# VectorE's order, the move of f, the normalization of x1 and the last gates in a window and row attention kernel

### What does this kernel compute?

```python
x = x + window_attention(_gn(x))    # windows 8 x 8, shifted by 4, 2 heads of 32; softmax over 64 keys
x = x + row_attention(_gn(x))

# _gn: 32 groups of 2 channels, mean and variance over all rows and columns of an image
# row_attention, for each image row of 64 positions:
f = jnp.einsum('bhwc,ck->bhwk', x, Wf) + bf          # k = 8
g = jnp.einsum('bhwc,ck->bhwk', x, Wg) + bg
h = jnp.einsum('bhwc,co->bhwo', x, Wh) + bh          # o = 64
attn = jax.nn.sigmoid(jnp.einsum('bhik,bhjk->bhij', f, g))
out = jnp.einsum('bhij,bhjo->bhio', attn, h)
```

### What was edited?

VectorE normalizes o ahead of adding the residual, and the input's statistics come after it, four of them in turn 0. The move of f, two masked operations of ScalarE, becomes one of VectorE, with f's halves in another order in memory; ScalarE still moves g, after f. GpSimd makes all of x1n, which has four buffers. The root is queued ahead of the score shift, and TensorE's moment matmul stands behind the first transpose of scores. y_out has four buffers. The last chunk's gate scores stand ahead of the transpose of the last but one residual.

```diff
+    X1N_BUFS = 4
+    Y_BUFS = 4
+        X_STATISTICS = {0: (ROWS, ROWS + 1, ROWS + 2, ROWS + 4), 1: (ROWS + 3, ROWS + 5), 2: (ROWS + 6,), 3: (ROWS + 7,)}
...
# GpSimd
+            def normalize_x1(i):
+
+                pair = i // ROWS
+                pool.wait_ge(shift_made, PAIRS + pair + 1)
+                if i >= X1N_BUFS:
+                    pool.wait_ge(h_done, i - X1N_BUFS + 1)
+                pool.tensor_scalar(x1n[i % X1N_BUFS][:, :].rearrange("p (s r x) -> p s r x", s=2, x=W),
+                                   chunk(image, i).rearrange("p (r s x) -> p s r x", s=2, x=W), rstd[1][:, pair:pair + 1],
+                                   shift[1][:, pair:pair + 1], ALU.mult, ALU.add).then_inc(x1n_ready, 1)
...
+                if i in (GN_X, GN_X1):
+                    n, p = (0, 1) if i == GN_X else (1, 0)
+                    inverse_root(n, p)
+                    make_shift(n, p)
+                elif i > GN_X1:
+                    normalize_x1(i - GN_X1 - 1)
                 for half in range(2):
                     shift_scores(i + 1, half)
-                if i == GN_X:
-                    inverse_root(0, 1)
-                    make_shift(1)
-                elif i == GN_X1:
-                    inverse_root(1, 0)
-            inverse_root(1, 1)
+            for i in range(2, CHUNKS):
+                if i == ROWS:
+                    inverse_root(1, 1)
+                    make_shift(1, 1)
+                normalize_x1(i)
...
# TensorE
-                if i in (GN_X, GN_X1):
-                    pe.wait_ge(o_ready, 2 * i - 1)
-                    group_moments(*((0, 1) if i == GN_X else (1, 0)))
                 queries_keys(i + 2)
                 if 0 < i < LOADS:
                     pe.wait_ge(o_ready, 2 * i - 1)
                     transpose_x(CHUNKS - LOADS + i)
                 if i:
                     transpose_scores(i, 0)
+                if i in (GN_X, GN_X1):
+                    pe.wait_ge(o_ready, 2 * i - 1)
+                    group_moments(*((0, 1) if i == GN_X else (1, 0)))
                 scores(i + 1)
...
+                if i == CHUNKS - 2:
+                    pe.wait_ge(gate_ready, i + 1)
+                    gate_scores(i + 1)
                 transpose_residual(i)
                 gate_values(i)
-                if i + 1 < CHUNKS:
+                if i < CHUNKS - 2:
                     gate_scores(i + 1)
...
# ScalarE
+            def move_g(i):
+
+                act.wait_ge(f_moved, i + 1)
                 rows = fg_bank(i)[:, 0:T // 2].rearrange("k (s q i) -> k s q i", s=2, q=2)
-                for b in range(2):
-                    act.activation(f_bd[u][:, :, :, b], rows, ACT.Identity, bias=bias_f_bd[:, b:b + 1],
-                                   scale=batch_mask[:, b:b + 1]).then_inc(fg_moved, 1)
...
             exponentials(i, 1)
             move_o(i - 1)
             act.wait_ge(g_cleared, UNROLL)
-            act.wait_ge(f_bias_made, 2)
-            move_fg(0)
+            move_g(0)
             i = CHUNKS - 1
             exponentials(i, 0)
...
# VectorE
+            def move_f(i):
+
+                dve.wait_ge(fg_done, i + 1)
+                if i >= 2:
+                    dve.wait_ge(gate_done, i - 1)
+                rows = fg_bank(i)[:, 0:T // 2].unsqueeze(1).to_broadcast([P, 2, T // 2])
+                dve.scalar_tensor_tensor(out=f_bd[i % 2][:].rearrange("k b s q i -> k b (s q i)"), in0=rows, scalar=bias_fg[:, :],
+                                         in1=batch_mask[:, :].unsqueeze(2).to_broadcast([P, 2, T // 2]), op0=ALU.add,
+                                         op1=ALU.mult).then_inc(f_moved, 1)
...
-                if i == GN_X1 + 1:
-                    dve.wait_ge(gn_rooted, PAIRS + 1)
-                    normalize_x1(0)
-                    normalize_x1(1)
                 add_bias(i + 1, 0)
                 add_bias(i + 1, 1)
                 find_max(i + 1, 0)
                 find_max(i + 1, 1)
...
-                if i < LOADS:
-                    x_statistics(CHUNKS - LOADS + i)
+                normalize_o(i, 0)
+                if i:
+                    if i == 1:
+                        dve.wait_ge(params_out, PARAMS_OUT)
+                    add_residual(i - 1)
+                for n in X_STATISTICS.get(i, ()):
+                    x_statistics(n)
                 if i in (GN_X - 1, GN_X1 - 1):
                     group_moments(*((0, 1) if i == GN_X - 1 else (1, 0)))
-                if i:
-                    add_residual(i - 1)
-                normalize_o(i, 0)
...
             i = CHUNKS - 1
             normalize_o(i - 1, 1)
+            dve.wait_ge(params_row, PARAMS_ROW)
+            dve.wait_ge(mask_made, 1)
+            move_f(0)
             x1_statistics(i - 2)
             normalize_o(i, 0)
+            move_f(1)
             add_residual(i - 1)
-            x1_statistics(i - 1)
             normalize_o(i, 1)
             move_h(0)
-            normalize_x1(2)
+            x1_statistics(i - 1)
+            move_f(2)
             add_residual(i)
             x1_statistics(i)
             group_moments(1, 1)
             for i in range(CHUNKS):
                 if i + 1 < CHUNKS:
                     move_h(i + 1)
-                if i + 3 < CHUNKS:
-                    if i + 3 == ROWS:
-                        dve.wait_ge(gn_rooted, 2 * PAIRS)
-                    normalize_x1(i + 3)
+                if 0 < i < CHUNKS - 2:
+                    move_f(i + 2)
                 finish(i)
```

More of the change, by code:

```diff
@@ L56, in shifted_window_then_row_attention @@
     SHARED = 4
-    FG_PARTS = 4
     XN_PARTS = 3
@@ L63, in shifted_window_then_row_attention @@
     V_BUFS = 3
+    X1N_BUFS = 4
+    Y_BUFS = 4
+    G_PARTS = 2
     assert 2 * C == P and T == 512 and HEADS * Q == P and K <= KP and CHUNKS % UNROLL == 0 and ROWS % UNROLL == 0
@@ L118, in shifted_window_then_row_attention @@
         batch_mask = sb("batch_mask", [P, 2])
-        bias_f_bd = sb("bias_f_bd", [P, 2])
         bias_h = sb("bias_h", [P, C])
@@ L141, in shifted_window_then_row_attention @@
         root_var, root_err = sb("root_var", [P, 1]), sb("root_err", [P, 1])
-        shift = sb("shift", [P, PAIRS])
+        shift = [sb(f"shift{n}", [P, PAIRS]) for n in range(2)]
         x_in = [sb(f"x_in{n}", [P, RP, 2, C]) for n in range(SLOTS)]
@@ L157, in shifted_window_then_row_attention @@
         o_t = [sb(f"o_t{u}", [P, 2, HT]) for u in range(2)]
-        x1n = [sb(f"x1n{u}", [P, T]) for u in range(2)]
+        x1n = [sb(f"x1n{u}", [P, T]) for u in range(X1N_BUFS)]
         f_bd = [sb(f"f_bd{u}", [P, 2, 2, 2, W]) for u in range(2)]
@@ L165, in shifted_window_then_row_attention @@
         gate_t = [sb(f"gate_t{u}", [P, 2, 2, 2, W]) for u in range(2)]
-        y_out = [sb(f"y_out{u}", [P, RP, 2, C]) for u in range(2)]
+        y_out = [sb(f"y_out{u}", [P, RP, 2, C]) for u in range(Y_BUFS)]
         qk_bank = ps("qk_bank", [P, 2, 512])
@@ L204, in shifted_window_then_row_attention @@
         batch_set = sem("batch_set")
-        f_bias_made = sem("f_bias_made")
+        mask_made = sem("mask_made")
         scaled = sem("scaled")
@@ L236, in shifted_window_then_row_attention @@
         x1n_ready = sem("x1n_ready")
-        fg_done, fg_moved = sem("fg_done"), sem("fg_moved")
+        fg_done, f_moved, g_moved = sem("fg_done"), sem("f_moved"), sem("g_moved")
         h_done, h_moved = sem("h_done"), sem("h_moved")
@@ L240, in shifted_window_then_row_attention @@
         y_done, y_ready = sem("y_done"), sem("y_ready")
-        stored = [sem(f"stored{u}") for u in range(2)]
+        stored = [sem(f"stored{u}") for u in range(Y_BUFS)]
         ZEROED, MADE, GN_STEPS = 5, 2, 5
@@ L291, in _ @@
             for i in range(CHUNKS):
-                u = i % UNROLL
+                u = i % Y_BUFS
                 sp.wait_ge(y_ready, i + 1)
@@ L295, in _ @@
                     sp.dma_start(dram, sbuf).then_inc(stored[u], 16)
-            for u in range(UNROLL):
-                sp.wait_ge(stored[u], sum(transfers(i % ROWS) for i in range(u, CHUNKS, UNROLL)))
+            for u in range(Y_BUFS):
+                sp.wait_ge(stored[u], sum(transfers(i % ROWS) for i in range(u, CHUNKS, Y_BUFS)))
         @block.gpsimd
@@ L372, in normalize @@
                 for src, dst in windows(chunk(image, i), xn[u][:, :]):
-                    pool.tensor_scalar(dst, src, rstd[0][:, pair:pair + 1], shift[:, pair:pair + 1],
+                    pool.tensor_scalar(dst, src, rstd[0][:, pair:pair + 1], shift[0][:, pair:pair + 1],
                                        ALU.mult, ALU.add).then_inc(xn_ready, 1)
@@ L390, in inverse_root, with make_shift @@
                     pool.tensor_tensor(y, y, root_err[:, :], ALU.mult).then_inc(gn_rooted if k == NEWTON - 1 else root_step, 1)
-            def make_shift(p):
-                pool.wait_ge(gn_rooted, p + 1)
-                pool.tensor_scalar(shift[:, p:p + 1], group_mean[0][:, p:p + 1], rstd[0][:, p:p + 1], -1.0, ALU.mult,
```

(46 more changed lines are left out.)

3 lines of the change are left out of this document (removed).

### What does the profiler show before the change?

One profiled execution on the slowest core, in us unless ns is written; L12 is line 12 of the kernel. 1 busy time (PEld: TensorE's weight loads), 2 busy tenths in 40 slices (PEclk: granted clock), 3 DMA queues, 4 the chain that ended last, 5 costly groups with the idle time before them and its releaser, 6 DMA issues.

```text
span 183.6 us, 8306 instructions
## 1 busy us (share of the span) xinstructions
PE 158.4 (86%) x3632; PEld 121.1 (66%) x3632; DVE 133.2 (73%) x313; ACT 128.8 (70%) x226; POOL 77.7 (42%) x153
## 2 busy tenths in 40 slices
PE   4968958969968999999999799588779999999890
PEld 4857747748656777777777577375556877778670
DVE  0457699697796988898888967797767666675541
ACT  2445778767674887787878668456956998999750
POOL 8999383370661686674457517234000500000000
PEclk9999999999999999999999999999999999999997
DMA  6998920000000000000000000000002443433424
GB/s 137 217 164 186 228 46 5 16 5 0 4 4 0 4 4 4 4 0 4 5 4 4 0 4 4 0 4 0 4 4 67 104 98 89 111 92 99 118 72 107
DMA packets 35764, 9.25 MB, mean 50 GB/s; under 512 B 35696, under 2 KB 35696, under 8 KB 35728
## 3 DMA queue, kind: packets, MB, share of 16 engines
q1 hardware_dynamic: 33296, 8.08, 20.7%
q10 hardware_dynamic: 2112, 0.52, 1.5%
q0 software_dynamic: 320, 0.12, 0.4%
HBM read 4.52 MB, written 4.19 MB: 47 GB/s over the span
## 4 chain that ended last, share of the span: by engine, by line
PE 54%; DVE 24%; SPq 6%; POOL 6%; DMA 4%; issue 3%; ACT 1%; DVEq 0%; POOLq 0%
PE s_bank L484 8%; DVE scores_s L894 6%; PE pt_bank L512 6%; SPq L279 6%; PE pt_bank L663 5%; PE qk_bank L463 5%; PE pt_bank L650 5%; PE o_bank L607 5%; DVE row_max L899 4%; DVE image L918 4%; PE qk_bank L623 4%; DMA x_in<-in_x_dram 4%; PE o_bank L530 4%; PE s_bank L637 3%; DVE stats L844 3%
## 5 line engine op out<-in xcount | busy, mean ns | idle before, releaser
L401 POOL TENSOR_TENSOR scores_s<-scores_s,row_max 128x512 f32<-128x512 f32 x32 | 32.9, 1048 | 47.9 <-DVE row_max L899 47.9
L894 DVE TENSOR_TENSOR scores_s<-s_bank,score_bias 128x512 f32<-128x512 f32 x32 | 20.7, 685 | 12.1 <-PE s_bank L484 11.9
L757 ACT ACTIVATE probs_t<-pt_bank 128x512 f32<-128x512 f32 x32 | 19.1, 596 | 10.0 <-PE pt_bank L512 10.0
L530 PEld LDWEIGHTS o_bank<-v_bd,probs_t 128*64 128x64 f32 x512 | 17.6, 137 | 9.0 <-issue 7.9
L742 ACT ACTIVATE k_bd<-qk_bank,bias_k_bd,head_mask 128x512 f32<-128x512 f32 x30 | 23.4, 783 | 0.0
L512 PE MATMUL pt_bank<-ident,scores_s 128*128 128x128 f32 x128 | 20.8, 285 | 2.3 <-DVE image L918 1.2
L530 PE MATMUL o_bank<-v_bd,probs_t 128*64 128x66 f32 x512 | 21.9, 228 | 0.7 <-ACT image L722 0.7
L738 ACT ACTIVATE q_t<-qk_bank,bias_qs 128x512 f32<-128x512 f32 x15 | 10.3, 687 | 16.4 <-PE qk_bank L463 16.4
L899 DVE TENSOR_REDUCE row_max<-scores_s 128x8 f32<-128x512 f32 x32 | 20.4, 676 | 0.1
L1008 DVE COPY y_out<-pt_bank 128x512 f32<-128x512 f32 x16 | 11.1, 691 | 12.1 <-PE pt_bank L663 10.9
L512 PEld LDWEIGHTS pt_bank<-ident,scores_s 128*128 128x128 f32 x128 | 13.5, 140 | 9.5 <-POOL scores_s L401 5.1
(11 more groups left out here) (108 smaller groups left out, 294.1 us busy)
## 6 DMA issues: line engine op xcount, KB each, us to landing
out_dram<-y_out SPq DMA_DIRECT2D x28, 128.0 KB, 2.4
x_in<-in_x_dram SPq DMA_DIRECT2D x24, 128.0 KB, 3.4
x_in<-in_x_dram ACTq DMA_DIRECT2D x4, 128.0 KB, 4.3
x_in<-in_x_dram SPq DMA_DIRECT2D x8, 64.0 KB, 2.9
out_dram<-y_out SPq DMA_DIRECT2D x8, 64.0 KB, 2.0
rel_run<-in_L_conv_rel_pos_dram POOLq DMA_DIRECT2D x4, 28.2 KB, 5.5
bias_qkv<-in_L_conv_b_qkv_dram POOLq DMA_DIRECT2D x6, 0.2 KB, 2.8
w_qkv_bd<-in_L_conv_W_qkv_dram SPq DMA_DIRECT2D x2, 48.0 KB, 3.0
```

The costliest lines, as they stand in the source:

```text
L401: pool.tensor_tensor(p, p, row_max[i % 2][:, half].unsqueeze(2).to_broadcast([P, NW, Q]), ALU.subtract).then_inc(s_shifted, 1)
L530: last = pe.matmul(by_window[t2 * Q:(t2 + 1) * Q, :, b, h], probs_t[i % 2][:, half, t2 * HEADS + h, b * Q:(b + 1) * Q], v_bd[i % V_BUFS][: ...
L757: act.activation(probs_t[i % 2][:, half].rearrange("p t q -> p (t q)"), pt_bank[:, half], ACT.Exp).then_inc(exp_done, 1)
L894: dve.tensor_tensor(scores_s[i % 2][:, half].rearrange("p (t2 w) k -> p t2 (w k)", t2=2), s_bank[:, half].rearrange("p (t2 x) -> p t2 x", ...
```

### How long did it take before?

| | value |
|---|---|
| time, median of 3 runs (lowest to highest) | 186.34 us (185.55 to 186.39) |
| the profiled execution: time, span | 185.35 us, 183.6 us |
| TensorE matmul busy | 158.4 us (86%) |
| VectorE busy | 133.2 us (73%) |
| ScalarE busy | 128.8 us (70%) |
| GpSimd busy | 77.7 us (42%) |
| chain that ended last, by engine | TensorE 54%, VectorE 24%, GpSimd 6% |

### Did it help?

Faster: a run takes 3.7% less time than it did.

The changed kernel takes 179.54 us (median of 4 executions, 178.73 to 180.53), against 186.37 us for the kernel before beside it. The ratio is 0.9627 with a 95% interval of 0.9548 to 0.9706, which is 5.5 to 8.4 us less. The page of the kernel after shows the load moved as the diff says: ScalarE falls from 128.8 to 112.6 us, GpSimd rises from 77.7 to 90.5 us, VectorE from 133.2 to 135.5 us, and TensorE does the same work in a shorter span.

A forecast was written before the change was run, and what follows sets the result against it. TensorE was taken to have almost no gap in stage one's turns except waits for VectorE, and to run gapless at 2.7 us per output chunk. Sum: 186.3 - 3.0 - 2.6 + 1.0 + 0.7 = 182.4 us, range 180.0 to 184.8.

The forecast's parts named there:

- x1n on GpSimd: Second group norm: taking x1n off VectorE removes 1.00 us for two chunks there, part of the 2.6 us credited.
- The turns: Stage one: o_tok ahead of residual and statistics removes TensorE waits of 1.51 and 2.31 us; 3.0 of 3.8 us credited.
- The second norm: Second group norm: earlier root and x1n off VectorE remove TensorE waits of 1.3 and 2.2 us; 2.6 of 3.5 us credited.
- The passage between the stages: Last chunk's exponentials on ScalarE stand behind g, which waits for f: 2 us later, 1.0 us lost at the end.
- The last gates: End of kernel: gates ahead of the residual transpose wait for the gate idle, moving the last two outputs by about 0.7 us.
- Stage two: Output chunks: TensorE runs without gaps at 2.7 us each, so freed ScalarE time and extra y buffers bring nothing.
- strongest way to the other side: VectorE and GpSimd close stage one's turns as before, f on VectorE stretches output chunks beyond 2.7 us: 188.0 us; slower 0.05.

### Why was the prediction wrong?

**What made the kernel faster.** Two parts together, and not one of them: VectorE normalizes o ahead of the residual and the statistics, and the root and the moments matmul have new places in their queues. With both put back the kernel took 1.0018 (0.9949 to 1.0087) of the time before, against 0.9627 with both in place. With VectorE's order put back alone it took 0.9838, with the queue places put back alone 0.9832. The changes that stay in place then come to about nothing together: in the trace with both parts put back x1n on GpSimd goes with 2.25 us less at the second norm, and the passage and the last gates cost 2.1 us. TensorE executes in order, and in turns 1 to 5 of the kernel before it stood 4.4 us waiting for o_tok (0.29, 1.51, 0.33 and 2.31 us). Those turns went from 36.36 to 32.54 us.

**The turns: right in kind, too small by 0.8 us.** The prediction counted two waits, 1.51 and 2.31 us, and credited 3.0 of their 3.8 us, since VectorE or GpSimd would then close the turn. The trace has 3.8 us. Two smaller waits of the same kind, 0.29 and 0.33 us, went too. What closed the turns afterwards was TensorE's own work (6.40 us, no idle time in three turns) and, around the moments, waits of 0.45 us for them and 0.55 us for the score shift. The credit of 3.0 us is the term that was off by most.

**The second norm: right in size.** For the moments, root and x1n 2.6 us were credited and 2.43 measured. How it comes about is more mixed than the prediction had it. With the two main parts put back and x1n left on GpSimd, this stretch was 2.25 us shorter than before, which points to x1n, though x1n was not put back by itself; the queue places were worth 1.0 us more; and VectorE's new order cost 0.8 us here, 0.5 of it because the residual, for which the next score transpose waits, comes later (TensorE waits 0.85 and 0.89 us for it in two turns, against 0.60 and 0.60 with the old order).

**x1n on GpSimd: as expected.** The prediction took x1n off VectorE at no cost. One chunk took 0.77 us there against 0.54 us on VectorE, on an engine that was idle. The Trainium skill's page "Perfetto Trace Analysis", section "Optimizing Scalar/DVE Operations", warns that GpSimd and VectorE share a port of SBUF, so that moving work from one to the other might not help. Here it did not show: VectorE's bias additions took 686 ns on average with x1n on GpSimd and 685 ns without, the statistics 683 and 684 ns, and in stage two, where GpSimd makes most of x1n, the output copies 691 ns in both.

**The passage between the stages: too dear by 0.4 us.** The exponentials of the last chunk were to stand behind f and g, and they do: ScalarE idles 3.55 us until VectorE has moved f, and TensorE then waits 0.63 us for the exponentials. The prediction put the cost at 1.0 us; it was 0.58 us. What else changed there nearly cancels: waits of 0.48 us for o_tok and 0.40 us for x1n are gone, and one of 0.67 us for ScalarE's move of o is new. What it would be with f on ScalarE as it was stays open: in the run with f on ScalarE its bias was made late, and TensorE waited 1.27 us for the same exponentials.

**The last gates: right in kind, 0.2 us too cheap.** Put ahead of the residual transpose, they wait for the gate with nothing to do meanwhile; 0.7 us forecast. From the last h projection to the last output copy the changed kernel took 5.06 us and the kernel before 4.12 us; with the gates alone put back it was 4.06 us. The times don't resolve it: 179.35 us with the gates put back, 179.54 us without.

**Stage two: right, in the traces.** TensorE was said to run at 2.7 us per chunk whatever ScalarE and the output buffers do. It sets 2.70 us for a chunk before and after, with f on VectorE or on ScalarE, with two buffers or four. The prediction's strongest way to the other side, f stretching each chunk, needed VectorE to be full. It idles 0.44 us ahead of each copy. The kernel before lost 1.16 us of VectorE's time to a store once, and TensorE did not feel it.

**The step that failed.** The prediction summed four terms, -3.0 for the turns, -2.6 for the second norm, +1.0 for the passage and +0.7 for the gates, 3.9 us in all. The traces have -3.82, -2.43, +0.58 and +0.94, and 0.56 us less behind the last output copy, 5.3 us in all. So the term that failed first is the credit for the turns: it held back 0.8 us because VectorE or GpSimd would close them, and they gave back the 3.8 us in full. The passage was 0.4 us too dear, and the end of the span stood in the sum at nothing. The times have 6.8 us (5.5 to 8.4). That leaves some 1.5 us, for which the sum has no term either.

The most likely bearer of this rest is TensorE's granted clock. With both main parts put back, the matmuls right behind a 2.32 us wait ran at a granted clock of 0.72 in that stretch, part of it at the lower level, and the turn took 7.53 us in place of 5.96. Over a whole execution the granted clock had a median of 0.987 in 11 executions of the kernel before and 0.987 in 8 with both parts put back, against 0.995 in 15 executions of the four kernels with both parts in place. At equal clock the gain is close to the traced one: 183.7 against 178.73 us at 0.999 and 0.998, 185.35 against 179.5 at 0.995, 186.15 against 180.53 at 0.987, so 5.0 to 5.8 us. That is few executions, and the mean clock alone does not set the time: one with the gates put back took 179.07 us at a mean of 0.946. No run held the waits and changed the clock alone, so that the shorter waits raised the clock is argued and not shown. The Trainium skill, page "TensorE: Matmul & The Clock Gate", section "What's actually happening", says that activity of TensorE releases the throttle; the row behind the 2.32 us wait agrees in direction, while the kernel before went through a wait of 2.31 us at the same place in its profiled execution without a fall.

**What stays open.** The times of the two single undoings (3.9 and 3.8 us) add up to more than the total, and each is more than its traced 2.4 and 2.2 us. Each ratio has an interval of about 0.75% on either side, so a part of this is measurement. With VectorE's order put back 0.8 us more is a fall of the clock in the passage, and stage two was 2.2 us longer in that profile and 1.6 us in the other, by gaps that no wait for an engine explains. What x1n on GpSimd is worth with both main parts in place was not tried, nor were f and the output buffers put back together. The 0.56 us between the last output copy and the end of the span (4.35 us before, 3.79 after) is not the buffers: with two it was 3.76 us, and in all six experiments between 3.76 and 3.86 us. Its cause was not found.

### What carries over to other kernels?

Where one engine is nearly full and runs in order, list its waits stretch by stretch and ask of each what the releasing engine did just ahead that nobody was waiting for: statistics and a residual ahead of the operand cost 2.6 us in five turns here, and the cure is an exchange of lines. Undo two such cures together as well as singly: here each alone cost nearly 4 us by the times and both together 6.0 us by the medians and 7.3 by the ratios, so neither single run tells the share of a part. Take care that an undoing brings back all of the old arrangement, the place of its small preparations too. And before an instruction is pulled forward, look at what filled the wait it moves into: the last gates went ahead of a transpose that had hidden the gate, and cost 0.9 us in the trace.

### What did the runs show of the hardware?

- The granted clock falls behind waits of TensorE in some executions and not in others of nearly the same instructions. Turn 0 took 5.54 us in the kernel before and with f on ScalarE, and 7.15, 7.20 and 7.16 us in the changed kernel, with the queue places put back and with both parts put back, where granted clocks of 0.76, 0.76 and 0.80 stand in that stretch. A stretch compared between two traces needs its clock beside it.
- In stage two TensorE has gaps labelled issue that come in other places in each trace: 0.73 us in the kernel before, none listed in the changed kernel, 0.53 and 0.44 us with VectorE's order put back. From the fourth output copy to the fourteenth, beyond ten periods of 2.70 us, they and their like made 1.5 us in the profile before and 0.2 us after. In the profiles of the changed kernel with one thing put back they made 2.3 us (VectorE's order), 1.7 (queue places), 0.3 (both), 1.2 (f), 0.5 (gates) and 1.2 (two buffers). Of these edits only those of f, the gates and the buffers touch stage two, so the difference of 1.3 us between the two single traces is within what varies without them. A gap labelled issue can be a plain wait: the 0.63 us in the passage ended 0.1 us behind the exponential that the matmul needs. The profile lists 29 packets and 0.48 MB on the queue of instructions, some 17 KB each. The Trainium skill, page "Runtime: NRT & Kernel Launch", section "Instruction fetch mechanics", says that instructions are fetched in blocks of 16 KiB while the engine runs; the packet size agrees. That these fetches make the gaps was not tried.
